# GpSimd's and ACT's order within a step, the spreading of q in quarters, and the dequantisation's shift and mask

## The edit

- SyncE, first step: q is spread in quarters at first. The first quarter has a semaphore of its own (q_first), the load of the next x follows it, then the second quarter, then the second half. q_parts and q_diag get four sections where they had two; in later steps the DMAs still carry a half.
- GpSimd: in slots 2, 4 and 6 the half sums come ahead of the root of x's variance; of the two output sums, the first moves from slot 6 to slot 2.
- ACT: x is normalised in slot 7 of the step before (it was slot 0), and the first take-out of slot 7 comes ahead of that slot's exponential.
- VectorE: the dequantisation's shift and mask are one tensor_scalar where they were a tensor_tensor and a tensor_scalar (TensorE's waits count accordingly). In slot 0 the rest of the probabilities comes between the two v_diag operations; it stood behind both and behind the row sum and reciprocal.

The diff, without the lines that only give the rearranged views of q_parts or renumber a wait:

```diff
@@ -124,10 +124,10 @@
         xn = sb("xn", [P, PAIRS, T])
         q32 = sb("q32", [P, T])
         k32 = sb("k32", [P, T])
-        q_parts = sb("q_parts", [P, 2, PAIRS, 2, T // 2], F16)
+        q_parts = sb("q_parts", [P, 4, PAIRS, 2, T // 4], F16)
         k_parts = sb("k_parts", [P, 2, PAIRS, T], F16)
         k_diag = [sb(f"k_diag{i}", [P, PAIRS, 2, 2, TP], F16) for i in range(2)]
-        q_diag = sb("q_diag", [P, 2, PAIRS * 2 * NU // 2, H, QB], F16)
+        q_diag = sb("q_diag", [P, 4, PAIRS * 2 * NU // 4, H, QB], F16)
         v_pairs = sb("v_pairs", [P, 2, TP, 2], F16)
         v_parts = [sb(f"v_parts{i}", [P, 2, 2 * NU * KB], F16) for i in range(2)]
         v_diag = sb("v_diag", [P, 2, NU, H, NB, HD], F16)
@@ -310,7 +311,7 @@
                               ).then_inc(k_spread, 16)
 
         def zeros_of_q(half):
-            return q_diag[:, half, :, :, :].rearrange("p u h t -> p (u h t)").bitcast(F32)
+            return q_diag[:, 2 * half:2 * half + 2, :, :, :].rearrange("p f u h t -> p (f u h t)").bitcast(F32)
 
         def zeros_of_k(par):
             return k_diag[par][:, :, :, :, :].rearrange("p q b a t -> p (q b a t)").bitcast(F32)
@@ -387,10 +388,15 @@
                     sp.wait_ge(q_zeroed[half], 1)
                 else:
                     sp.wait_ge(scored, at.shift(-1).after(8, 4 * half + 3))
+                quarters_of_q(range(2 * half, 2 * half + 2), q_spread[half])
+
+            def quarters_of_q(some, signal):
+
+                rows = slice(some[0], some[-1] + 1)
                 for h in range(H):
-                    sp.dma_start(q_diag[h:P:H, half, :, h, :],
-                                 q_parts[h:P:H, half, :, :, :].rearrange("p q a (u t) -> p (q a u) t", t=QB)
-                                 ).then_inc(q_spread[half], 16)
+                    sp.dma_start(q_diag[h:P:H, rows, :, h, :].rearrange("p f u t -> p (f u) t"),
+                                 q_parts[h:P:H, rows, :, :, :].rearrange("p f q a (u t) -> p (f q a u) t", t=QB)
+                                 ).then_inc(signal, 16)
 
             def step(at, done2, done, cur, nxt):
                 more = at.k + 2 < STEPS
@@ -432,8 +438,11 @@
                 sp.dma_start(words[c], rows).then_inc(words_in, 16)
             sp.dma_start(bv_sb, bv.rearrange("(j e) -> j e", e=2).unsqueeze(0).broadcast_to([NB, 32, 2])
                          ).then_inc(bv_in, 16)
-            spread_q(Step(0, 0), 0)
+            sp.wait_ge(q_rest, 2)
+            sp.wait_ge(q_zeroed[0], 1)
+            quarters_of_q(range(0, 1), q_first)
             load_x(Step(0, 1))
+            quarters_of_q(range(1, 2), q_spread[0])
             spread_q(Step(0, 0), 1)
             load_c(Step(0, 1))
             sp.dma_start(bo_sb, twice(bo.unsqueeze(1))).then_inc(late_in, 16)
@@ -501,14 +510,15 @@
                 for s in slots:
                     if cur and not done and s == 2:
                         root(at.shift(1), mean_var, x_var, rstd, shift, x_rstd)
+                    for st, o in lagged_octet(s, SUM_LAG, cur, done, at):
+                        half_sums(st, o)
                     if cur and s == 6 and at.k + 2 < STEPS:
                         root(at.shift(2), mean_var, x_var, rstd, shift, x_rstd)
-                    for st, o in lagged_octet(s, SUM_LAG, cur, done, at):
-                        half_sums(st, o)
                     for st, o in lagged_octet(s, NORM_LAG, cur, done, at):
                         normalise(st, o)
+                    if done2 and nxt and s == 2:
+                        outputs(at.shift(-2), 0)
                     if done2 and nxt and s == 6:
-                        outputs(at.shift(-2), 0)
                         outputs(at.shift(-2), 1)
                     if done and s == 7:
                         root(at.shift(-1), mean_var2, x1_var, rstd2, shift2, x1_rstd)
@@ -684,18 +694,23 @@
                         main_of_x2t(at.shift(-2), 1)
                     if done2 and s in (2, 3):
                         ffn_out(at.shift(-2), s - 2)
-                    if nxt and s == (0 if done else 2):
+                    if cur and not done and s == 2:
                         norm_x(at.shift(1))
+                    if cur and s == 7 and at.k + 2 < STEPS:
+                        norm_x(at.shift(2))
                     if nxt and s in (3, 4):
                         q_taken_out(at.shift(1), s - 3)
                     if nxt and s in (4, 5):
                         k_taken_out(at.shift(1), s - 4)
                     if nxt and s in (5, 6):
                         v_half_out(at.shift(1), s - 5)
+                    if cur and s == 7:
+                        take_out(at, 0)
                     if cur:
                         exp_bank(at, s)
                     for st, o in lagged_octet(s, TAKE_LAG, cur, done, at):
-                        take_out(st, o)
+                        if s < 7:
+                            take_out(st, o)
                     for st, q in lagged(s, TURN_LAG, cur, done, at):
                         main_of_probs(st, q)
                     if done and s == 7:
@@ -902,10 +917,8 @@
 
                 if c == 0:
                     dve.wait_ge(words_in, 16 * KC)
-                in_order(dequant, dve.tensor_tensor(words[c], words[c],
-                                                    shift_i[:, 0:1].broadcast_to([P, OUT_F]),
-                                                    ALU.logical_shift_right))
-                in_order(dequant, dve.tensor_scalar(words[c], words[c], 15, None, ALU.bitwise_and))
+                in_order(dequant, dve.tensor_scalar(words[c], words[c], shift_i[:, 0:1], 15,
+                                                    ALU.logical_shift_right, ALU.bitwise_and))
                 dve.wait_ge(spread, 2 * c + 1)
                 in_order(dequant, dve.tensor_tensor(lev_h, words[c], ps_t[c % 2][:, :], ALU.subtract))
                 dve.wait_ge(spread, 2 * c + 2)
@@ -929,7 +942,9 @@
                     if nxt and s in (5, 6):
                         rest_of_v(at.shift(1), s - 5)
                     if done and s == 0:
-                        v_diagonals(at.shift(-1), 1, range(2, NB))
+                        v_diagonals(at.shift(-1), 1, range(2, 3))
+                        rest_of_probs(at.shift(-1), SLOTS - REST_LAG)
+                        v_diagonals(at.shift(-1), 1, range(3, NB))
                     if done and s == 1:
                         turn_v(at, 1)
                     if cur and s in (2, 4):
@@ -1116,7 +1131,9 @@
                 bank = ps_s[k % S_BANKS]
                 if k == 0:
                     pe.wait_ge(k_spread, at.before(K_SPREAD) + K_SPREAD)
-                if k in (0, 4):
+                if at.k == 0 and k == 0:
+                    pe.wait_ge(q_first, SPREAD)
+                elif k in (0, 4) or at.k == 0 and k == 2:
                     pe.wait_ge(q_spread[k // 4], at.before(SPREAD) + SPREAD)
 
                 if k >= S_BANKS:
@@ -1132,7 +1149,7 @@
                         cell = (u * PAIRS + pr) * 2 * KB
                         for qp, kp in ((0, 0), (0, 1), (1, 0)):
                             last = pe.matmul(bank[:, cell:cell + 2 * KB].rearrange("p (b w) -> p b w", b=2),
-                                             q_diag[:, k // 4, (pr * 2 + qp) * NU // 2 + blk % (NU // 2), :, :]
+                                             q_diag[:, k // 2, (pr * 2 + qp) * NU // 4 + blk % (NU // 4), :, :]
                                              .rearrange("p h t -> p (h t)"),
                                              k_diag[at.par][:, pr, :, kp, blk * QB:blk * QB + KB],
                                              start=False, stop=False, skip_group_check=True)
```

More of the change, by code:

```diff
@@ L214, in build @@
         spread = sem("spread")
+        q_first = sem("q_first")
         laid = sem("laid")
@@ L469, in rest_of_q @@
                 pool.wait_ge(q_out, at.after(2, pr))
-                pool.tensor_tensor(q_parts[:, :, pr, 1, :], q32[:, :].rearrange("p (f t) -> p f t", f=2),
+                pool.tensor_tensor(q_parts[:, :, pr, 1, :], q32[:, :].rearrange("p (f t) -> p f t", f=4),
                                    q_parts[:, :, pr, 0, :], ALU.subtract).then_inc(q_rest, 1)
@@ L603, in q_taken_out @@
                 if at.k == 0:
-                    act.activation(q_parts[:, :, pr, 0, :], q_bank(at, pr).rearrange("p (f t) -> p f t", f=2),
+                    act.activation(q_parts[:, :, pr, 0, :], q_bank(at, pr).rearrange("p (f t) -> p f t", f=4),
                                    ACT.Identity, bias=bq_sb[:, 0:1]).then_inc(q_out, 1)
@@ L612, in q_taken_out @@
                 act.activation(q32[:, :], ps_m[0][:, :], ACT.Identity, bias=bq_sb[:, 0:1])
-                act.activation(q_parts[:, :, pr, 0, :], ps_m[0][:, :].rearrange("p (f t) -> p f t", f=2), ACT.Identity,
+                act.activation(q_parts[:, :, pr, 0, :], ps_m[0][:, :].rearrange("p (f t) -> p f t", f=4), ACT.Identity,
```

(12 more changed lines are left out.)

## The program it belongs to

```python
# x, ctx: (32, 64, 512); heads 8, window 16
def xattn(x, cond):                      # x is layernormed over its last axis
    q = Wq @ x + bq; k = Wk @ cond + bk; v = Wv @ cond + bv
    k, v = pad(k), pad(v)                # 8 left, 7 right
    idx = arange(T)[:, None] + arange(16)[None, :]
    dots = einsum('bhdt,bhdtw->bhtw', q, k[:, :, idx]) * hd ** -0.5
    out = einsum('bhtw,bhdtw->bhdt', softmax(dots), v[:, :, idx])
    return Wo @ out + bo
x = x + xattn(layernorm(x), ctx)
W = (w4bit - z[g_idx]) * scales[g_idx]   # 512 x 512, unpacked from int32 words
x = x + ((layernorm(x) @ W).astype(float16) + bias)
```

## The kernel as it stood

| | before |
|---|---|
| time, median of 3 runs | 323.67 us (323.64 to 323.82) |
| the profiled execution: time, span | 323.7 us, 321.9 us |
| PE busy | 278.7 us, 87% of the span |
| DVE busy | 270.4 us, 84% |
| ACT busy | 209.1 us, 65% |
| POOL busy | 188.5 us, 59% |
| chain that ended last | PE 55%, DVE 34%, issue 5%, ACT 3% |

### Its profile

The page is one execution under the profiler, slowest core; times in us unless marked ns, Lnnn a source line. Parts: engine busy times, 40 slices in busy tenths (PEclk is TensorE's granted clock), DMA queues, the critical chain, the costliest instruction groups (busy, mean ns, idle before and its releaser), DMA issues.

```text
span 321.9 us, 9614 instructions
## 1 busy us (share of the span) xinstructions
PE 278.7 (87%) x3869; PEld 188.1 (58%) x3869; DVE 270.4 (84%) x500; ACT 209.1 (65%) x414; POOL 188.5 (59%) x158
## 2 busy tenths in 40 slices
PE   6848876889979998999899997999899789889874
PEld 2224545766566666774676666665677367776641
DVE  5699598997899689987998789959996789799774
ACT  4621472779396966787496939695778748655842
POOL 8700867468453796469845895389556965346120
PEclk9965597999999999999999999999999999999999
DMA  4796227622763076604671276306740537000212
GB/s 135 173 144 107 65 43 119 103 68 42 119 100 75 7 91 150 154 1 57 177 114 54 40 125 104 128 14 73 166 84 2 59 93 113 3 4 0 100 69 98
DMA packets 148421, 27.13 MB, mean 84 GB/s; under 512 B 135440, under 2 KB 139668, under 8 KB 148376
## 3 DMA queue, kind: packets, MB, share of 16 engines
q1 hardware_dynamic: 147512, 25.98, 41.6%
q10 hardware_dynamic: 864, 0.53, 0.8%
HBM read 13.91 MB, written 4.19 MB: 56 GB/s over the span
## 4 chain that ended last, share of the span: by engine, by line
PE 55%; DVE 34%; issue 5%; ACT 3%; ACTq 1%; POOL 1%; POOLq 0%; DVEq 0%
PE ps_o L1177 10%; PE ps_s L1134 9%; DVE v_diag L828 9%; PE ps_m L1196 7%; PE ps_m L1209 6%; PE ps_t L1159 5%; PE ps_m L1094 4%; PE ps_m L1102 4%; DVE pt L849 3%; DVE row_max L834 3%; PE ps_s L1144 3%; DVE v_parts L817 3%; PE ps_s L1126 3%; PE ps_m L1111 2%; DVE row_sum L840 2%
## 5 line engine op out<-in xcount | busy, mean ns | idle before, releaser
L497 POOL TENSOR_TENSOR probs<-probs,inv_sum 128x1024 f32<-128x1024 f32 x32 | 61.2, 1913 | 57.3 <-DVE inv_sum L845 57.3
L642 ACT ACTIVATE probs<-ps_s 128x512 f32<-128x512 f32 x64 | 38.3, 598 | 60.0 <-PE ps_s L1144 59.5
L1177 PEld LDWEIGHTS ps_o<-pt,v_diag 128*128 128x128 f16 x1488 | 49.7, 98 | 42.4 <-issue 25.2
L1177 PE MATMUL ps_o<-pt,v_diag 128*128 128x64 f16 x1488 | 53.9, 193 | 17.6 <-DVE pt L849 10.7
L828 DVE TENSOR_SCALAR v_diag<-v_parts,batch_of_row 128x2048 f16<-128x2048 f16 x64 | 57.9, 945 | 12.5 <-PE ps_o L1177 12.5
L1134 PEld LDWEIGHTS ps_s<-k_diag,q_diag 128*128 128x128 f16 x1536 | 57.2, 101 | 10.3 <-issue 2.7
L1134 PE MATMUL ps_s<-k_diag,q_diag 128*128 128x64 f16 x1536 | 58.9, 197 | 0.0
L834 DVE TENSOR_REDUCE row_max<-ps_s 128x16 bf16<-128x512 f32 x64 | 43.4, 678 | 14.9 <-PE ps_s L1134 14.8
L661 ACT ACTIVATE att<-ps_o 32x256 f32<-32x256 f32 x124 | 46.0, 371 | 2.9 <-PE ps_o L1177 1.8
L491 POOL TENSOR_TENSOR half_sum<-probs 128x512 f32<-128x512 f32 x32 | 41.9, 1308 | 6.6 <-ACT probs L642 6.5
L849 DVE TENSOR_TENSOR pt<-ps_t,pt 128x512 f16<-128x512 f32 x62 | 40.2, 649 | 0.0
(11 more groups left out here) (134 smaller groups left out, 419.5 us busy)
## 6 DMA issues: line engine op xcount, KB each, us to landing
x_sb<-in_x SPq DMA_DIRECT2D x8, 512.0 KB, 3.9
c_sb<-in_ctx SPq DMA_DIRECT2D x8, 512.0 KB, 4.2
q_diag<-q_parts SPq DMA_DIRECT2D x128, 32.0 KB, 2.5
xr_sb<-in_x SPq DMA_DIRECT2D x8, 512.0 KB, 4.0
k_diag<-k_parts SPq DMA_DIRECT2D x28, 128.0 KB, 2.4
result<-x SPq DMA_DIRECT2D x14, 256.0 KB, 2.6
x<-in_L_ffn_qweight SPq DMA_DIRECT2D x4, 256.0 KB, 4.5
k_diag<-k_parts ACTq DMA_DIRECT2D x4, 128.0 KB, 4.2
```

The source lines that it names most:

```text
L497: pool.tensor_tensor(src, src, inv_sum[:, o % 2, :].unsqueeze(2).broadcast_to([P, CELLS, KB]), ALU.mult).then_inc(normed, 1)
L642: act.activation(bank_of_probs(k), ps_s[k % S_BANKS][:, :], ACT.Exp, scale=float(HD) ** -0.5).then_inc(exped, 1)
L1177: last = pe.matmul(value_banks(at, q // 2)[:, q % 2, cell:cell + 64], v_diag[:, vp, 4 * q + j, half * HH:(half + 1) * HH, :, :] .rearrange ...
```

## A guess before measuring

TensorE and VectorE were taken to alternate in the chain of waits that bounds steady steps. From 323.7 us, minus 1.5 (steady steps), minus 2.2 (dequantisation), plus 1.0 (half sum) gave 321.0 us, range 318.2 to 324.2.

## Timing with the edit

Change in run time: +1.9%.

The changed kernel takes 329.60 us (median of 4 runs, 328.41 to 330.57) where the kernel before takes 323.65 us: it is slower, ratio 1.0191, 95% interval 1.0146 to 1.0235. The profiled executions have spans of 326.6 and 321.9 us. Of the median difference, 5.95 us, the two traces hold 4.7 us; the profiled execution of the changed kernel was the fastest of its four runs (328.41 us).

The account below looks back on a forecast made before the run.

Parts of the forecast that it names:

- The half sum beside the pair: GpSimd's half sum beginning beside slot 5's v_diag pair: a mean cost of 0.17 us in each of six steps, 1 us.
- the strongest way to the slower side: Half sum (1.29 us) holds up the second v_diag fully in six steps: +7.7 us, ending at 327.7; slower side 0.16.
- the dequantisation: VectorE, first 45 us: four merged operations of 0.45 to 0.6 us return 1.9 to 2.8 us; 2.2 counted.
- the rest of the probabilities: VectorE's subtraction for pt moved ahead of one v_diag: 0.15 to 0.3 us in each of seven steps, together 1.5 us.
- The reading that the row maximum would still end at 164.89: TensorE's next product needs the row maximum, still ending at 164.89, against the product at 165.23.
- The values themselves: TensorE can start its values 1.7 us earlier, as VectorE's subtraction for pt moves ahead.
- The new order on ACT: Last exponential ends about 1.3 us later; its half sum stands behind GpSimd's root anyway, so VectorE's row sum does not wait.
- The output sum in slot 2: On GpSimd in slot 2: takes time that was idle; no term in the sum.
- the normalising of x in slot 7: On ACT: falls into its wait of 2.98 us before the last exponential; no term in the sum.
- the earlier first quarter of q: First step: gives nothing beyond the dequantisation's gain, since VectorE stands in the chain there.

## Afterwards

### Why the prediction was wrong

The forecast was 321.0 us with a range of 318.2 to 324.2; the kernel took 329.6 us, slower where faster was expected. **The main cause is that GpSimd's half sum, moved ahead of the root in slot 6, overlaps the two v_diag operations of slot 5 on VectorE and holds one of them up.** The half sum is GpSimd's first addition for the row sums of the probabilities, the root its power for the layernorm's scale, and v_diag VectorE's expansion of v, two operations in a row. The pair grew from 2.34 to 3.35 us on the chain that sets the end, in each of steps 1 to 5, and from 1.40 to 2.44 us in step 0. In steps 1 to 5 it is the second v_diag that waits (1.77 us instead of 0.74), in step 0 the first (1.78 instead of 0.74). With only that exchange undone the kernel took 322.34 us; with only that exchange made, the kernel before took 329.66 us at the fastest and 334.18 in the median of four, against 323.36; with the order kept and the half sum held back until the pair was done, the changed kernel took 321.34 us.

- What failed first is the size of one term. The half sum beside the pair was counted with a mean of 0.17 us in each of six steps, 1 us in all. It measured 1.01 us in each of five and 1.04 in the first, 6.1 us. The prediction named the mechanism as the strongest way to the slower side, with 1.29 us a step, a full half sum, and 327.7 us; it gave that side 0.16. Five steps that are alike can only pay the price five times or not at all, so a mean of a small fraction was no likely case. With 6.1 us in place of 1.0 the forecast's own sum is 326.1 us, outside its range. The kernels with one part each give an estimate of the other 3.5 us: the dequantisation fell short by 1.5 us (0.7 for 2.2), the rest of the probabilities by 0.9 (0.6 for 1.5), and ACT's take-out cost 1.1; each of the three is uncertain by 0.7 to 0.9 us.
- The trace before could have decided it. Its step 6 has no root in slot 6, its half sum follows k_parts directly, and its pair takes 3.36 us and its step 35.77 us instead of 34.75. The prediction read one steady step and not the one that already had the new order.
- The dequantisation was counted with 2.2 us, out of 1.9 to 2.8 for a merged operation of 0.45 to 0.6 us. The four shifts of the kernel before stand in its chain with 0.70, 0.60, 0.61 and 1.44 us and the masks with 0.44 each, 5.11 us in all, so the prediction's own figures give 2.7 to 3.3 us; the sum was too low. The merged operation took 0.49 us, and 0.74 once with the merging alone. That VectorE then reached the v_diag pair behind the last of them 2.21 us sooner, close to the 2.2 counted, is in part luck: the rest went where TensorE's scores now stood in the chain (24.90 to 27.22 us), and not VectorE. The pair then came to overlap GpSimd's subtractions for q and k, took 2.94 us instead of 1.86, and left 1.13 us. The kernel with that alone took 322.62 us against 323.36, interval 0.9951 to 1.0003. The prediction added gains in time on one engine and did not ask what the earlier engine would run into.
- The rest of the probabilities ahead of one v_diag was counted with 0.15 to 0.3 us a step, 1.5 us in all. The reading that the row maximum would still end at 164.89 was exact (164.89 after the shift of 3.09 us). The gain was misread: the prediction compared this with 165.23, where the chain puts TensorE's product behind the row maximum, but the product's own record starts at 165.06, as it overlapped the end of the values. In the changed kernel it starts 7.86 us behind the residual sum instead of 7.97. The values themselves, which the prediction let start 1.7 us earlier, started 0.26 us earlier, as TensorE's scores and eight products stand ahead of them in its order. Left are 0.1 us a step: 34.65 us instead of 34.75 with that alone, 0.7 us in seven steps.
- The new order on ACT was held to be off the path, with the exponential ending 1.3 us later and its half sum behind the root in any case. In steady steps this was right: the exponential came 1.34 us later and the half sum's place did not move the pair of slot 0. At the end of step 0 no root stands ahead of it, as no step is done yet. With the take-out ahead of the exponential alone the half sum met the v_diag pair of slot 0 of step 1, 2.30 us instead of 1.41, and the kernel took 324.44 us against 323.36.
- The output sum in slot 2, the normalising of x in slot 7 and the earlier first quarter of q had been given no effect. They were not tried alone. VectorE reached its pair at 40.98 us in the changed kernel and at 41.39 with the merging alone; whether those 0.41 us are the quarter's is not shown. With the half sum held back, all the other parts together make the kernel 0.6% faster than before, 1.0 us of it in step 6, which the change itself did not alter.

The spans of the two profiled executions differ by 4.7 us and the medians by 5.95; where the slower runs lost the rest was not looked into. A lower granted clock behind the long pair was seen in the kernel with the exchange alone, not in the steady steps of the changed kernel's profiled execution.

### What to carry to other kernels

Before an instruction of GpSimd is moved, look at what VectorE does in the stretch it moves into, and whether those operations grow when GpSimd is busy: compare the same operation's length in all its places in the trace. If one engine's operation gets longer with equal work, order the two engines so that the off-path one waits. Here a wait that made GpSimd idle for 2 us in a step was worth 8.3 us in the kernel, 7.3 of which the old order gave back too. And look in the trace before for a step, often the first or the last, that already has the new order: it is an experiment that costs nothing.

### What the runs showed of the hardware

- VectorE's f16 tensor_scalar on 128x2048 (a record of 0.73 to 0.75 us alone) and GpSimd's tensor_tensor exclude each other instruction by instruction: a pair took 1.40 us alone, 2.34 behind one GpSimd operation of 1.16 us, and 3.35 with a second one queued (1.28 us alone), which got in between the two. GpSimd's power of two elements (0.70 us alone, 1.15 to 1.30 beside v_diag) ended beside the second v_diag, which kept its 0.74 us, and the pair stayed at 2.34 us.
- DMA traffic did not go with it: before the change the pair took 1.38 us in a stretch where the DMA engines were 95% busy and GpSimd did nothing, and 2.06 where they moved nothing and GpSimd was at a half sum. Windows of the kernel before, VectorE busy in v_diag, granted clock, DMA share, GB/s:

```profile
133.70:135.10 1.40, 1.38 (x2) 1.00 0.95 290
141.50:143.60 2.10, 2.06 (x2) 1.00 0.00 0
```

- VectorE's int32 tensor_tensor with both inputs in SBUF took 0.68 to 0.69 us in three places of the kernel before and 1.51 us, beside GpSimd, in the fourth (40.15 us; 1.44 of it in the chain). The tensor_scalar that does both shift and mask took 0.46 to 0.49 us in all four places in the changed kernel, and 0.74 us in the fourth (39.19 us) with the merging alone.
- In the kernel with the exchange alone, two of the five long pairs of steps 1 to 5 were followed by TensorE at a mean granted clock of 0.54 for 3.6 us and 0.57 for 4.0 us, about 1.7 us lost each time. None of the five in the changed kernel's profiled execution was.
